# The third layer of a four-layer kernel: maxima and sums of eight heads in one transposed block, second scores five steps behind the first, and the last layer's weights loaded after it

## The chip, the cores and the metric

The kernel runs on one core of a Trainium2 chip. The metric is the device time of one launch in microseconds (us), given as the median of several runs. Lower is better.

## What is computed

Four layers run one after the other on x of shape (16, 256, 128): 16 batches of 256 tokens of 128 features. Each layer normalises x and adds an attention branch and a feed-forward branch to it. The layers are counted from 0, as in the code, so the third layer is "layer 2", and it is the one that is changed:

```python
xn = _layernorm(x, axis=-1)
x = x + _L2_attn_ref(xn, ...) + _L2_ffn_ref(xn, ...)

def _L2_attn_ref(hidden_states, Wq, Wk, Wv, Wf, bf, Wo):     # nh = 16 heads of d = 8
    ...
    def _forgetting_attn(q, k, v, g):
        scores = jnp.einsum('bqhd,bkhd->bhqk', q, k) * scale
        gc = jnp.cumsum(g, axis=1).transpose(0, 2, 1)
        scores = scores + gc[:, :, :, None] - gc[:, :, None, :]
        ...
        scores = jnp.where(causal, scores, -jnp.inf)
        probs = jax.nn.softmax(scores.astype(jnp.float32), axis=-1).astype(q.dtype)
        return jnp.einsum('bhqk,bkhd->bqhd', probs, v)
    ...
    f = jax.nn.log_sigmoid((hidden_states @ Wf.T + bf).astype(jnp.float32))
    o_fwd = _forgetting_attn(q, k, v, f)
    o_bwd = flip(_forgetting_attn(flip(q), flip(k), flip(v), flip(f)))
    o = jnp.concatenate([o_fwd.reshape(B, T, H), o_bwd.reshape(B, T, H)], axis=-1)
    return o @ Wo.T
```

So the attention branch has 16 heads of 8 features and is done twice, forward and backward in time. I call this the wide attention. The feed-forward branch `_L2_ffn_ref` is a small transformer of depth 2: per depth a shift of tokens, a projection to queries, keys and values, l2 norms and a rotation of queries and keys, local attention in windows of 64 (8 heads of 64 features), and a feed-forward part with a Gelu. Layer 3 is linear attention beside a mixture of experts; only the loading of its weights is changed.

## The kernel before

**Rounds and steps.** Layer 2 works on one batch at a time in a software pipeline. A *round* has 24 steps (`ROUND`, line 1455): steps 0 to 15 each hold one pair of wide heads, steps 16 to 23 each hold one pair of local heads (four pairs for each depth). Since 16 heads in two directions make 32, they are 16 pairs. Four heads of one direction (two pairs) are a *group*. The table `BESIDE` (line 1464) names the other work of each step, some of it for the batch ahead or behind. There are 13 full rounds ("body") and six with part of the work at the ends; 16 rounds in all have wide work.

**What a wide pair goes through.** TensorE multiplies queries by keys (`scores`, line 1810), after writing the causal mask into the bank with small matmuls (`pe_masks`, line 245). These *first scores* serve only to find the row maxima, which VectorE reduces in two halves (`dve_max_two`, lines 276 and 277) into the tile `tops`. Once a group's maxima are there, TensorE transposes the tops (line 1905), and VectorE subtracts the transposed maxima from the queries of the group (`queries_less_maxima`, line 2256) into `qm`. TensorE then forms the scores again, transposed and already less the maxima (*second scores*, in the same function, from `qm` and `kT`); ScalarE takes their exponential (line 2078) into `probsT`; TensorE multiplies by the values of four heads, with a column of ones for the sums (`pe_values_four`, line 268); ScalarE copies that to `sumsT` (line 2091); TensorE transposes it (line 1877); and VectorE divides by the sums (`normalised`, lines 2230 and 2233). At the end of the round `wide_o` transposes the result of each direction and `wide_out` projects it.

**Lags.** Second scores of pair j run at step j + 3, so in steps 3 to 18. The tops of group g are transposed at step 2g + 2, its values run at step 2g + 5 and its sums are transposed at step 2g + 6. So tops take the even steps 2 to 16, values the odd steps 5 to 19, and sums the even steps 6 to 20.

**Banks.** PSUM is dealt out in rings (class `Ring`, line 1547). Ring A has one buffer of two banks for first scores, ring B one buffer of two banks for second scores, ring C two banks for maxima, values, sums and the local products, ring G two banks for everything else. `fill` makes TensorE wait until the reader has taken the last use of that bank. So the masks of a step's first scores wait until VectorE has reduced those of the step before. The local pairs in steps 16 to 23 use A or B, by the string `LOCAL_BANKS` (line 1459).

**Order on each engine.** There is no scheduler: each engine walks the steps in a fixed order. On TensorE a step runs `scores`, `maxima`, `weighted` (values, sums, local values), `turned` (transposes of local probabilities), and then the step's row of `BESIDE` (line 2024). ScalarE casts the wide queries of the batch ahead in `wide_q` (four instructions, line 2121), and keys in `wide_k`, into `qT` and `kT`.

**Weights of layer 3.** They have their own place in SBUF, held from before layer 2 on (`hold(ctx, 3)`, line 2952). SP issues their loads at the start of layer 2 (`g.issue_last_loads(sp)`, line 1762; the issuing line is 2928). In layer 3 all engines wait for them at the start (`g.wait_layer(..., 3)`).

## Time and profile before

| what | value |
|---|---|
| median of 3 runs | 2804.76 us |
| lowest and highest run | 2801.93 and 2811.17 us |
| span of the profiled execution | 2799.8 us |
| TensorE (PE) busy in it | 2430.5 us, 87% |
| VectorE (DVE) busy | 1929.2 us, 69% |
| ScalarE (ACT) busy | 1681.0 us, 60% |
| GpSimd (POOL) busy | 943.5 us, 34% |

The profile is of one execution. Its span is 5.0 us below the median of the runs. Layer 2 lies between about 663 us, where SP issues the loads of layer 3's weights, and 2196 us, where VectorE's first instructions of layer 3 stand. A busy share over the whole span mixes four layers, so the layer is read from stretches and timelines of its own. In a timeline a row is one instruction, or several like it in a row ("x16"); a bracket at its end gives the idle time of the engine just before and what ended it.

### The profile page before, as it was taken

Reading aid. Unit: us, or ns where it says so; the run is one execution under the profiler, and the core shown is the slowest. Engines: PE = TensorE matmul, PEld = TensorE weight load, DVE = VectorE, ACT = ScalarE, POOL = GpSimd, SP = SyncE. Lnnn points to the kernel's source line nnn. Section 1 sums busy time; section 2 is a strip of 40 time slices with the busy share of each in tenths; the row PEclk is TensorE's granted clock in tenths of the full one; section 3 lists DMA queues with packets and bytes.
Section 4 is the critical chain, followed back from the end, with each engine's and each line's share of the span. In section 5 each row is a group of like instructions: output and inputs, shape, how many; then the busy total and the mean of one; then the engine's idle time right before and its main releaser. Section 6 shows DMA issues by size and latency. Waiting matters only on the chain. (4 is left out here: it accounts for less than half of the span.)

```text
span 2799.8 us, 76539 instructions
## 1 busy us (share of the span) xinstructions
PE 2430.5 (87%) x30232; PEld 1813.6 (65%) x30232; DVE 1929.2 (69%) x5770; ACT 1681.0 (60%) x3663; POOL 943.5 (34%) x948
## 2 busy tenths in 40 slices
PE   6858999996889999999999999999997668999964
PEld 6745677774556666666666666666565548999943
DVE  5556544444567677767677767767664599999988
ACT  3434555553445555555655655555653498999997
POOL 3325200003242444335442444334422172111167
PEclk9959999997899999999999999999998699999997
DMA  7201355552000000000000000000000015666511
GB/s 214 39 13 41 109 157 157 149 157 87 11 15 12 17 10 15 12 17 10 18 15 12 17 10 16 12 15 8 13 14 7 1 52 176 194 201 200 186 43 52
DMA packets 104304, 175.17 MB, mean 63 GB/s; under 512 B 16272, under 2 KB 73744, under 8 KB 103824
## 3 DMA queue, kind: packets, MB, share of 16 engines
q1 hardware_dynamic: 94608, 153.20, 18.3%
q0 software_dynamic: 8192, 16.79, 2.1%
q8 instruction: 246, 4.03, 0.6%
q14 instruction: 106, 0.87, 0.1%
q10 hardware_dynamic: 1152, 0.27, 0.0%
HBM read 130.50 MB, written 26.74 MB: 56 GB/s over the span
## 5 line engine op out<-in xcount | busy, mean ns | idle before, releaser
L2046 POOL TENSOR_TENSOR l_qk_raw<-l_qk_raw,l_rot 128x512 f32<-128x512 f32 x128 | 162.1, 1266 | 659.5 <-DVE l_ssm L2337 656.1
L257 PE MATMUL bank<-l_kT,l_qT 32*128 32x128 f32 (+1 forms) x3072 | 356.9, 351 | 8.5 <-DVE l_qm L1382 7.3
L257 PE MATMUL bank<-l_qm,l_kT 32*128 32x128 f32 (+1 forms) x3072 | 352.4, 348 | 0.0
L2078 ACT ACTIVATE l_probsT<-bank 128x768 f32<-128x768 f32 x256 | 207.6, 811 | 225.4 <-PE bank L257 225.2
L276 DVE TENSOR_REDUCE l_tops<-bank 128x2 f32<-128x256 f32 (+1 forms) x384 | 196.8, 512 | 146.2 <-PE bank L257 144.1
L893 POOL DMA_INDIRECT back<-sorted_y,pos x128 | 125.4, 980 | 378.6 <-DMA sorted_y<-l_y_tile 347.8
L2752 DVE RECIPROCAL l_rden<-l_den 128x256 f32<-128x256 f32 x128 | 223.9, 1749 | 29.0 <-ACT l_den L2663 28.5
L277 DVE TENSOR_REDUCE l_tops<-bank 128x2 f32<-128x512 f32 (+1 forms) x384 | 227.8, 593 | 0.0
L257 PEld LDWEIGHTS bank<-l_kT,l_qT 32*128 32x128 f32 x3072 | 207.0, 191 | 17.5 <-DVE l_qm L1382 9.9
L2047 POOL TENSOR_TENSOR l_rinv<-l_ssm,w_neg_half 128x8 f32<-128x8 f32 x128 | 211.7, 1654 | 0.0
L257 PEld LDWEIGHTS bank<-l_qm,l_kT 32*128 32x128 f32 x3072 | 204.4, 189 | 0.0
L245 PEld LDWEIGHTS bank<-masks 32*128 32x128 bf16 x6144 | 77.2, 93 | 187.9 <-DVE l_tops L277 127.2
L1301 ACT ACTIVATE l_probsT<-bank 128x768 f32<-128x768 f32 x128 | 103.7, 810 | 130.8 <-PE bank L257 130.8
L2589 POOL TENSOR_TENSOR l_attnT<-l_q_feat,l_rden 128x256 f32<-128x256 f32 x104 | 77.1, 741 | 301.8 <-DVE l_rden L2752 296.1
L2331 DVE TENSOR_REDUCE l_ss<-l_sq 128x8 f32<-128x512 f32 x128 | 87.5, 684 | 126.8 <-ACT l_sq L2138 126.5
L245 PE MATMUL bank<-masks 32*128 32x64 bf16 x6144 | 129.2, 192 | 51.4 <-DVE l_tops L277 41.1
L2102 ACT ACTIVATE l_probs<-bank,l_negmax 128x128 f32<-128x128 f32 x512 | 146.4, 379 | 40.1 <-DVE l_negmax L2215 40.1
L886 POOL DMA_INDIRECT sorted_x<-l_xn,pos x128 | 123.8, 967 | 126.8 <-DVE pos L1023 55.3
L268 PE MATMUL bank<-l_probsT,l_vs 128*32 128x256 f32 (+1 forms) x3072 | 165.6, 333 | 0.5 <-ACT l_probsT L1301 0.5
L1969 PE MATMUL bank<-w_qkv,l_hT 128*128 128x512 f32 x256 | 147.7, 661 | 21.1 <-DVE l_rot L2335 17.4
L2085 ACT ACTIVATE l_probs2T<-bank 128x512 f32<-128x512 f32 x128 | 77.2, 603 | 131.9 <-PE bank L1862 131.9
L2215 DVE TENSOR_REDUCE l_negmax<-bank 128x4 f32<-128x512 f32 x128 | 88.0, 688 | 81.9 <-PE bank L1808 81.9
(362 smaller groups left out, 6772.0 us busy)
## 6 DMA issues: line engine op xcount, KB each, us to landing
l_expert<-in_experts SPq DMA_DIRECT2D x72, 768.0 KB, 4.2
l_expert<-in_experts SPq DMA_DIRECT2D x72, 578.0 KB, 3.5
l_x_tile<-sorted_x SPq DMA_DIRECT2D x144, 64.0 KB, 4.1
sorted_y<-l_y_tile SPq DMA_DIRECT2D x144, 64.0 KB, 3.8
l_v_half<-l_v SPq DMA_DIRECT2D x32, 264.0 KB, 3.2
sorted_x<-x_all SPq DMA_DIRECT2D x18, 256.0 KB, 4.2
l_v_half<-l_v SPq DMA_DIRECT2D x32, 132.0 KB, 3.2
l_x<-in_x SPq DMA_DIRECT2D x8, 256.0 KB, 5.1
```

The lines of the kernel that those rows point to most:

```text
L245: pe.matmul(diagonal(bank)[:, :, m * SLOT:(m + 1) * SLOT], mask[rows, m, :], g.eyes[rows, :, :], start=(m == 0), stop=False, skip_group_ch ...
L257: lasts.append(pe.matmul(bank[:, at:at + n * P], lhs[:, c * P:(c + 1) * P], rhs[:, x0 * P:(x0 + n) * P], start=False, stop=(i == 1), skip_ ...
L268: last = pe.matmul(bank[SLOT * j:SLOT * (j + 1), x0 * P:(x0 + n) * P], vs[:, c, h, :], pt[:, j, at:at + n * P], start=(i == 1), stop=(i == ...
L276: dve.tensor_reduce(tops[:, 0, :], two[:, :, 0:s], AX.X, ALU.max)
L277: return dve.tensor_reduce(tops[:, 1, :], two[:, :, s:AW], AX.X, ALU.max)
L893: pool.indirect_dma_start(q.back[:, c % GB, k, :], None, ybuf, bass.IndirectOffsetOnAxis(q.pos[:, k, c:c + 1], 0)).then_inc(gathered[c % G ...
L1969: G.filled(pe.matmul(b[:, :], hT[l][:, c * P:(c + 1) * P], w["qkv2"][:, l, (i // 2) * INNER:(i // 2 + 1) * INNER], start=True, stop=True), ...
L2046: pool.tensor_tensor(whole, whole, rot[:, :], ALU.add).then_inc(rinv_ready[l], 1)
L2047: pool.tensor_tensor(rinv[l][:, i, :], ssm[l][:, i, :], g.neg_half[:, 0:LH], ALU.pow).then_inc(rinv_ready[l], 1)
L2078: Bt.took(act.activation(probsT[:, (j // 2) % 2, 2 * (j % 2):2 * (j % 2) + 2, :], two[:, :, 0:AW], ACT.Exp), rd, use)
L2102: last = act.activation(probs2[:, p % 2, i, c, :], two[:, i, c * P:(c + 1) * P], ACT.Exp, bias=negmax2[:, p % 2, i, c:c + 1])
L2752: dve.reciprocal(rden[:, n % 3, :], den[:, n % 2, :]).then_inc(rden_ready, 1)
```

## The change

**Eight heads in a block.** Two groups of one direction make an *octet*. The tile `tops` now holds the maxima of two groups in two neighbouring rows of each 32-row slot, so one pair of transposes serves eight heads. They stand at steps 4, 8, 12 and 16. VectorE then makes `qm` for both groups with two instructions that multiply the transposed block by a mask column (-1 in one row of the slot, 0 elsewhere) and add the queries. The values of an octet (`pe_values_eight`) go into one bank, 32 matmuls instead of twice 16 in two steps, at steps 9, 13, 17 and 21; its sums are copied and transposed once, at steps 10, 14, 18 and 22, and one normalisation serves eight heads. The columns of the value weight and the rows of the output weight are put in the matching order (`octet_heads`).

**Second scores five steps behind.** The second scores of pair j run at step j + 5, in steps 5 to 20. Local pairs of steps 16 to 20 use ring A, that of step 21 ring B, 22 A and 23 B. `wide_o` of the second direction moves from step 22 to step 23, and `wide_out` from step 23 to step 0 of the next round, where it waits for all earlier uses of ring G. `kT` and `vs` get two buffers, `probsT` three, `qm` four tiles. ScalarE waits for the last maxima before it casts the next queries, since `qm` is made of `qT`.

**Last weights.** The place for layer 3's weights is taken after layer 2 has given its own back. SP issues their loads at the start of layer 3, before its tile loop; only the router's weight (`gate3`) is loaded with those of layer 2. The waits for them move behind the ranking on TensorE, behind the norm on ScalarE, and behind the statistics on VectorE.

On TensorE, from the end of step 19 to the scores of step 20 of a full round. The first three rows are `wide_k` and `wide_v`; lines 1799 and 1808 are the local scores, line 1877 the transposes of sums, line 1894 the local values. Before:

```order
L1939 MATMUL bank<-w_ident,l2_cums 128x128 x4
L1943 MATMUL bank<-l2_xnT,w_k2 128x256 x2
L1949 MATMUL bank<-w_v2w,l2_xnT 128x128 x2
L1799 MATMUL bank<-masks16,ident16 64x256 x4
L1808 MATMUL bank<-l2_qkT1 64x64 x2
L1808 MATMUL bank<-l2_qkT1 64x128 x6
L1877 MATMUL bank<-w_ident,l2_sumsT 128x128 x2
L1894 MATMUL bank<-l2_v2_half0,l2_probs2T 64x66
```

The same place after, where lines 248 and 260 are masks and second scores:

```order
L1981 MATMUL bank<-w_ident,l2_cums 128x128 x4
L1985 MATMUL bank<-l2_xnT,w_k2 128x256 x2
L1991 MATMUL bank<-w_v2w,l2_xnT 128x128 x2
L248 MATMUL bank<-masks16 128x2x32 x8
L260 MATMUL bank<-l2_qm,l2_kT 128x128 x2
L260 MATMUL bank<-l2_qm,l2_kT 128x256 x2
L1839 MATMUL bank<-masks16,ident16 64x256 x4
L1848 MATMUL bank<-l2_qkT1 64x64 x2
L1848 MATMUL bank<-l2_qkT1 64x128 x6
L1936 MATMUL bank<-l2_v2_half0,l2_probs2T 64x66
```

Second scores now stand ahead of the local scores of step 20, and the transposes of the sums are gone from there.

On ScalarE, steps 20 and 21: the copy of turned local probabilities (2085, after: 2128), the exponentials of a local pair (2102, 2145) and the cast of the queries (2121, 2166). Before:

```order
L2085 ACTIVATE l2_probs2T<-bank 128x512
L2102 ACTIVATE l2_probs2<-bank,l2_negmax2 128x128 x4
L2121 ACTIVATE l2_qT<-bank,w_slots 128x2x256 x4
L2085 ACTIVATE l2_probs2T<-bank 128x512
L2102 ACTIVATE l2_probs2<-bank,l2_negmax2 128x128 x4
```

After:

```order
L2122 ACTIVATE l2_probsT<-bank 128x768
L2128 ACTIVATE l2_probs2T<-bank 128x512
L2145 ACTIVATE l2_probs2<-bank,l2_negmax2 128x128 x4
L2166 ACTIVATE l2_qT<-bank,w_slots 128x2x256 x4
L2134 ACTIVATE l2_sumsT<-bank 128x256
L2128 ACTIVATE l2_probs2T<-bank 128x512
```

An exponential of second scores (2122) stands ahead in step 20, and the copy of the last octet's sums (2134) right behind the cast.

On TensorE, step 5 and the start of step 6. Before (245 masks, 257 scores, 268 values, 1788 transposes of local queries and keys, 1975 a projection, 1905 tops):

```order
L268 MATMUL bank<-l_probsT,l_vs 32x256 x4
L268 MATMUL bank<-l_probsT,l_vs 32x128 x4
L1788 MATMUL bank<-w_ident,l_qk_raw 128x128 x4
L1975 MATMUL bank<-w_qkv,l_hT 128x512
L245 MATMUL bank<-masks 128x2x32 x16
L257 MATMUL bank<-l_kT,l_qT 128x128 x2
L257 MATMUL bank<-l_qm,l_kT 128x128 x2
L257 MATMUL bank<-l_kT,l_qT 128x256 x2
L257 MATMUL bank<-l_qm,l_kT 128x256 x2
L1905 MATMUL bank<-w_ident,l_tops 128x128 x2
L1877 MATMUL bank<-w_ident,l_sumsT 128x128 x2
```

After:

```order
L1828 MATMUL bank<-w_ident,l_qk_raw 128x128 x4
L2018 MATMUL bank<-w_qkv,l_hT 128x512
L248 MATMUL bank<-masks 128x2x32 x16
L260 MATMUL bank<-l_kT,l_qT 128x128 x2
L260 MATMUL bank<-l_qm,l_kT 128x128 x2
L260 MATMUL bank<-l_kT,l_qT 128x256 x2
L260 MATMUL bank<-l_qm,l_kT 128x256 x2
L1828 MATMUL bank<-w_ident,l_qk_raw 128x128 x4
L1828 MATMUL bank<-w_ident,l_xn 128x128 x2
```

The values and the transposes of tops and sums are gone from these two steps; what is left beside the scores is the work for the local heads.

The diff, cut to what the steps above touch:

```diff
+def pe_values_eight(pe, bank, vs, pt_of, way):
+    for k in range(2):
+        for i in (1, 0):
+            n, at, c, x0 = placed(way["parts_t"])[i]
+            for j in range(GH):
+                first = (2 * j + k) * SLOT - k * HALF
+                last = pe.matmul(bank[SLOT * j:SLOT * (j + 1), x0 * P:(x0 + n) * P], vs[:, c, first:first + SLOT],
+                                 pt_of(k)[:, j, at:at + n * P], start=(k == 0 and i == 1), stop=(k == 1 and i == 0),
+                                 skip_group_check=True)
...
-LOCAL_BANKS = dict(zip(ROUND[WPAIRS:], "AAABABAB"))
+LOCAL_BANKS = dict(zip(ROUND[WPAIRS:], "AAAAABAB"))
+LAG = 5
+OCTETS = WPAIRS // 4
+MAXIMA_AT = {4 * o + 4: o for o in range(OCTETS)}
+SECOND_AT = {j + LAG: j for j in range(WPAIRS)}
+VALUES_AT = {4 * o + 9: o for o in range(OCTETS)}
+SUMS_AT = {4 * o + 10: o for o in range(OCTETS)}
...
-    0: [('shift', 0), ('qk_t', 0, 0)],
+    0: [('wide_out',), ('shift', 0), ('qk_t', 0, 0)],
...
-    22: [('wide_o', 1), ('o', 0, 1), ('qk', 0, 3)],
-    23: [('out', 0), ('wide_out',)],
+    22: [('o', 0, 1), ('qk', 0, 3)],
+    23: [('out', 0), ('wide_o', 1)],
...
-    if item[0] in ("wide", "wide_o", "wide_out"):
+    if item[0] == "wide_out":
+        return "front"
+    if item[0] in ("wide", "wide_o"):
         return "wide"
...
-        qm = sb("qm", [P, S])
-        kT = sb("kT", [P, NT, S])
-        vs = sb("vs", [P, NC, NH, SLOT])
+        qm = sb("qm", [P, 2, 2, S])
+        kT = sb("kT", [P, 2, NT, S])
+        vs = sb("vs", [P, 2, NC, NH * SLOT])
         tops = sb("tops", [P, 2, NC, GH, SLOT])
-        probsT = sb("probsT", [P, 2, GH, AW])
+        probsT = sb("probsT", [P, 3, GH, AW])
...
-                        C.wait_taken(pe, rd, ("maxima", v[1] // 2))
+                        made_in = rd if second_stream(v[1]) == "wide" else previous(rd)
+                        C.wait_taken(pe, made_in, ("maxima", v[1] // 4))
...
-                            gi = use[1]
-                            Bt.wait_taken(pe, rd, ("wide", 2 * gi + 1))
+                            o, n = use[1], batch(rd, octet_stream(use[1]))
+                            Bt.wait_taken(pe, rd, ("wide", 4 * o + 3))
                             b = C.fill(pe, rd, use)
-                            h = GH * (gi % GROUPS)
-                            C.filled(pe_values_four(pe, b, vs, probsT[:, gi % 2, :, :], (FORWARD, BACKWARD)[gi // GROUPS],
-                                                    range(h, h + GH)), rd, use)
+                            heads = slice(o % 2 * OCTET * SLOT, (o % 2 + 1) * OCTET * SLOT)
+                            C.filled(pe_values_eight(pe, b, vs[:, n % 2, :, heads], lambda k: probs_of(n, 2 * o + k),
+                                                     (FORWARD, BACKWARD)[o // 2]), rd, use)
...
-                            A.wait_taken(pe, rd, ("wide", 2 * use[1] + 1))
+                            A.wait_taken(pe, rd, ("wide", 4 * use[1] + 3))
...
                     elif name == "wide_o":
-                        C.wait_taken(pe, rd, ("sums", GROUPS * (of[0] + 1) - 1))
+                        C.wait_taken(pe, rd, ("sums", 2 * of[0] + 1))
                         transposes(item, [on[:, of[0], c, :] for c in range(NC)])
                     elif name == "wide_out":
-                        b = G.fill(pe, rd, item, [("wide_o", y) for y in range(WAYS)])
+                        G.wait_earlier(pe, rd)
+                        b = G.fill(pe, rd, item)
                         for c in range(NC):
...
                         if use[0] == "wide":
                             two = Bt.read(act, rd, use)
                             j = use[1]
-                            Bt.took(act.activation(probsT[:, (j // 2) % 2, 2 * (j % 2):2 * (j % 2) + 2, :], two[:, :, 0:AW],
-                                                   ACT.Exp), rd, use)
+                            probs = probs_of(batch(rd, second_stream(j)), j // 2)
+                            Bt.took(act.activation(probs[:, 2 * (j % 2):2 * (j % 2) + 2, :], two[:, :, 0:AW], ACT.Exp), rd, use)
...
                     elif name == "wide_q":
+                        if "wide" in KINDS[rd[0]]:
+                            C.wait_taken(act, rd, ("maxima", OCTETS - 1))
                         b = G.read(act, rd, item)
...
-            dve.memset(vs[:, :, :, DH:SLOT], 0.0)
+            slots = vs[:, :, :, :].rearrange("p i c (h s) -> p (i c h) s", s=SLOT)
+            dve.memset(slots[:, :, DH:SLOT], 0.0)
...
-                            y, gi = use[1] // GROUPS, use[1] % GROUPS
+                            o = use[1]
                             b = C.read(dve, rd, use)
-                            C.took(dve.tensor_tensor(qm[:, :], qT[:, y, gi, :], b[:, 0:S], ALU.subtract), rd, use)
+                            for k in range(2):
+                                last = dve.scalar_tensor_tensor(out=qm[:, o % 2, k, :], in0=b[:, 0:S],
+                                                                scalar=g.slots[:, LESS + k:LESS + k + 1],
+                                                                in1=qT[:, o // 2, 2 * (o % 2) + k, :], op0=ALU.mult, op1=ALU.add)
+                            C.took(last, rd, use)
...
-            g.wait_layer(pe, 3)
+            g.wait_layer(pe, 2)
...
             rank_pe(pe, g, q, s, w["gate3"], turn_banks, logit_banks)
+            g.wait_layer(pe, 3)
...
-            g.wait_layer(act, 3)
             ch, made = Count(act, act_chain), {}
             norm_act(act, g, q, s, turn_banks)
+            g.wait_layer(act, 3)
+            act.wait_ge(setup_done, 1)
...
+            g.issue_last_loads(sp)
             tiles_sync(sp, q, s, experts, xbuf, ybuf, sent, s.down_full)
...
-            g.wait_layer(dve, 3)
             ch = Count(dve, dve_chain)
             dve.memset(neg_one[:, :], -1.0)
             dve.memset(eps[:, :], 1e-6)
+            stats_dve(dve, g, q, s, ch)
+            g.wait_layer(dve, 3)
             dve.tensor_scalar(bq_one[:, :], w["bq3"][:, :], 1.0, None, ALU.add)
             dve.tensor_scalar(neg_bk[:, :], w["bk3"][:, :], -1.0, None, ALU.mult)
             dve.tensor_scalar(neg_bq[:, :], w["bq3"][:, :], -1.0, None, ALU.mult)
             ch(dve.tensor_scalar(bk_one[:, :], w["bk3"][:, :], 1.0, None, ALU.add))
-
-            stats_dve(dve, g, q, s, ch)
+            dve.memset(q.pad[:, :], 0.0).then_inc(setup_done, 1)
...
-        "gate3": (3, [P, E]), "q3": (3, [P, FB * P]), "k3": (3, [P, FB * P]), "v3": (3, [P, FB * P]),
+        "gate3": (2, [P, E]), "q3": (3, [P, FB * P]), "k3": (3, [P, FB * P]), "v3": (3, [P, FB * P]),
...
-        hold(ctx, 3)
         if 2 in PHASES:
             layer2(nc, g, B, ybuf)
             g.sorting.next_layer()
+        hold(ctx, 3)
```

## Rows read from the trace of the kernel before

**Rows 1.** the profile page, part 1: engine, busy us, share of the span, instructions.

```profile
PE 2430.5 (87%) x30232; PEld 1813.6 (65%) x30232; DVE 1929.2 (69%) x5770; ACT 1681.0 (60%) x3663; POOL 943.5 (34%) x948
```

**Rows 2.** busy time by stretch: window, length, each engine's busy us, PEclk, DMA, GB/s.

```profile
1080.00:1170.00 90.00, 83.40 (x1214) 57.01 (x1202) 64.79 (x200) 51.70 (x107) 37.33 (x31) 1.00 0.06 14
```

**Rows 3.** groups by line, 1200 to 2000 us: busy us, mean ns | idle.

```profile
L2256 DVE TENSOR_TENSOR l_qm<-l_qT,bank 128x256 f32<-128x256 f32 x71 | 29.1, 410 | 0.0
...
L2121 ACT ACTIVATE l_qT<-bank,w_slots 128x512 f32<-128x512 f32 x36 | 25.3, 816 | 0.0
L2362 DVE SCALAR_TENSOR_TENSOR l_hidT<-bank,w_bup,l_gg 128x256 f32<-128x256 f32 x54 | 25.3, 482 | 37.5 <-ACT l_gg L2158 37.5
```

**Rows 4.** timeline of PE, one round: start, length, operation [wait before].

```profile
1317.28 0.29 PE L245 MATMUL bank<-masks 32*128 32x64 bf16 x8
...
1318.24 0.44 PE L1905 MATMUL bank<-w_ident,l_tops 128*128 128x128 f32 x2
...
1322.62 0.29 PE L245 MATMUL bank<-masks 32*128 32x64 bf16 x16
...
1326.45 0.86 PE L268 MATMUL bank<-l_probsT,l_vs 128*32 128x256 f32 x16
1327.23 0.66 PE L1788 MATMUL bank<-w_ident,l_qk_raw 128*128 128x128 f32 x4
...
1328.68 0.29 PE L245 MATMUL bank<-masks 32*128 32x64 bf16 x16
...
1329.65 0.44 PE L1905 MATMUL bank<-w_ident,l_tops 128*128 128x128 f32 x2
1329.92 0.38 PE L1877 MATMUL bank<-w_ident,l_sumsT 128*128 128x128 f32 x2
1330.14 0.60 PE L1788 MATMUL bank<-w_ident,l_qk_raw 128*128 128x128 f32 x4
...
1330.89 0.30 PE L245 MATMUL bank<-masks 32*128 32x64 bf16 x16
...
1333.76 0.29 PE L245 MATMUL bank<-masks 32*128 32x64 bf16 x16
...
1355.57 0.29 PE L245 MATMUL bank<-masks 32*128 32x64 bf16 x16 [1.52 <-DVE l_tops L277]
...
1359.69 0.30 PE L245 MATMUL bank<-masks 32*128 32x64 bf16 x16 [0.17 <-DVE l_tops L277]
...
1372.17 0.29 PE L245 MATMUL bank<-masks 32*128 32x64 bf16 x8
...
1373.13 0.30 PE L1799 MATMUL bank<-masks,ident 64*64 64x256 bf16 x4
```

**Rows 5.** timeline of DVE (VectorE), the same columns, in step 5.

```profile
1327.84 0.68 DVE L277 TENSOR_REDUCE l_tops<-bank 128x2 f32<-128x512 f32 x1
```

**Rows 6.** timeline of ACT (ScalarE), in step 21.

```profile
1390.30 2.81 ACT L2121 ACTIVATE l_qT<-bank,w_slots 128x512 f32<-128x512 f32 x4
```

**Rows 7.** timeline of PE, in step 21.

```profile
1393.25 0.41 PE L1788 MATMUL bank<-w_ident,l_on 128*128 128x128 f32 x2 [1.31 <-ACT l_qT L2121]
```

**Rows 8.** timeline of DVE, at the setup of layer 2.

```profile
664.78 0.70 DVE L2186 MEMSET l_vs<- 128x768 f32 x1
```

**Rows 9.** timeline of SP's queue, at the same place.

```profile
663.62 0.42 SPq L2928 DMA_DIRECT2D w_q<-in_q  x1
...
667.52 0.45 SPq L2928 DMA_DIRECT2D w_bout<-in_bout  x1
```

**Rows 10.** transfers issued from 600 to 780 us: KB each, us to landing.

```profile
w_v<-in_v SPq DMA_DIRECT2D x1, 512.0 KB, 5.8
```

**Rows 11.** timeline of DVE, at the start of layer 3.

```profile
2196.05 0.06 DVE L2723 MEMSET l_neg_one<- 128x1 f32 x1 [0.45 <-PEq L1610]
...
2205.24 0.30 DVE L953 TENSOR_SCALAR l_var<-l_mean_var 128x4 f32<-128x4 f32 x2
2214.56 0.29 DVE L963 COPY l_logits<-bank 128x128 f32<-128x128 f32 x1 [9.02 <-PE bank L853]
```

82 lines of the change are left out of this document (49 added, 33 removed).

## The prediction

> **What bounds the kernel now.** The page comes first: TensorE is busy for 87% of the span, VectorE for 69%, ScalarE for 60% [rows 1]. The change sits in layer 2, so the next view is the busy time by stretch. A stretch of 90 us in its middle has TensorE busy for 83.4 us, VectorE for 64.8 and ScalarE for 51.7, at a granted clock of 1.00, which is the level of 2.4 GHz [rows 2]. The queries are cast 36 times in 800 us, four casts to a round [rows 3], so a round takes about 89 us; the stretch of 90 us is about one round. TensorE is the fullest engine, but it is not free-running: 6.6 of those 90 us it is idle [rows 2], and the timeline of a round shows such idle time in brackets, with the engine and tile that ended it; ahead of step 13 it is 1.52 us on `l_tops`, VectorE's row maxima [rows 4]. A row of masks (L245) opens a step: 1317.28 is step 2, 1322.62 step 4, 1328.68, 1330.89 and 1333.76 steps 6 to 8, 1355.57 and 1359.69 steps 13 and 14, 1372.17 step 17.
>
> Those waits have one cause, and the reader should look for it before counting work. Ring A has a single buffer. Step t+1 may not start its masks until VectorE has reduced step t's scores. Scores take 0.97 us, then come two reductions, and in step 5 the second one ends at 1328.52 [rows 5] and the masks of step 6 start at 1328.68 [rows 4]. A step with little other work therefore lasts about 2.2 us whatever TensorE has left to do (step 6: 1328.68 to 1330.89). I call this **the loop**. Taking work off a step near that length gives nothing, and adding work to a full step costs all of it.
>
> **The change, part by part, in one full round** (13 of the 16 rounds with wide work are full).
>
> *Transposes.* The maxima are transposed four times instead of eight, and so are the sums. Back to back a pair takes 0.27 us for maxima (1329.65 to 1329.92) and 0.22 us for sums (1329.92 to 1330.14) [rows 4]. Four of each: -1.96 us of TensorE.
>
> *Second scores.* They ran in steps 3 to 18, now in 5 to 20. A step with first scores alone takes 0.96 us (step 2), a step with both 0.97 (step 6), a step with second scores alone 0.96 (step 17) [rows 4]: the two use different row groups and lie side by side, so in steps 3 and 4 their going saves nothing, and in steps 19 and 20 they stand alone and cost 0.96 each: +1.92. So TensorE's work stays as it was (-0.04), and the question is only where it now stands.
> The Trainium skill's page "TensorE: Matmul & The Clock Gate", section "Measured speedup vs the span model", gives 3.07 times, not 4, for four row tiles at once. By it, as an estimate, a step with all four groups would take 0.96 x 4 / 3.07 = 1.25 us, two such steps fewer would save 0.6, and the sum below would be 26 us instead of 35. The row (0.97 against 0.96) speaks against that, and I go by it.
>
> *Work taken from steps that the loop or VectorE sets.* Values of a group take 0.78 us (1326.45 to 1327.23) [rows 4] and move from steps 5, 7, 11, 15, 19 to 9, 13, 17, 21. Steps 5 to 7 lose 0.78 + 0.49 + 0.78 = 2.05 us. From step 4 to step 8 is 11.14 us now [rows 4]. There VectorE's step 4 gets two scalar_tensor_tensor for one subtraction: by the nearest rows 0.48 each against 0.41 [rows 3], +0.5 us, so step 4 to step 6 grows from 6.06 to 6.55; steps 6 and 7 then stand on the loop, 2.2 each. Together 10.95: 0.2 gained, 1.85 lost. Step 2 is already at the loop and step 8 is set by the Gelu chain on ScalarE: 0.27 + 0.22 removed, 0.05 gained, 0.44 lost. At the end of step 12 TensorE waits 1.52 us for the maxima, because VectorE is in the local queries' rotation; step 14's masks wait only 0.17 [rows 4], so step 13 is full and pays its added 0.78 in whole, plus 0.3 because its second scores now wait for two subtractions. Steps 10 to 16 otherwise lose 2.56 us of work, and VectorE's chain of the same steps gives back about 1.5 (an estimate between 0, all VectorE, and 2.56, all TensorE; I take the middle, as the waits of 1.52 and 0.17 stand side by side there): 1.05 lost. Sum: 1.85 + 0.44 + 0.3 + 1.05 = **+3.65**.
> The page "VectorE: DVE Perf Modes" of the skill, section on the TRN2 errata, prices any PSUM operand as (120 + 256) / 0.96 = 392 ns, the subtraction and its successor alike. By it step 4 would grow by 0.3 instead of 0.5 and the sum would be some 3 us lower; the rows (410 and 482 ns) differ, and I take them.
>
> *Work that falls into waits.* In step 21 wide_o waits 1.31 us until ScalarE has cast the queries, which takes 2.81 us from 1390.30 [rows 6, 7]. Now values (1.56 us) lie ahead of it; but they share ring C's two banks, and the transposes of the local probabilities need the bank that ScalarE frees by copying the sums, and that copy stands behind the cast on ScalarE. So a wait of some 1.0 us takes the place of 1.31, and 0.5 of the 1.56 is hidden. Steps 19 and 20 also hide part of their 0.96: 0.35 behind VectorE's rotation, 0.6 because the sums are gone from step 20. Step 3 no longer waits for the subtraction (0.2). Steps 18, 22, 23 and 0 lose 0.35, as the normalised octet is longer and local transposes wait for it. Net **-1.3**. wide_out moves from step 23 to step 0 with its addition on VectorE: the same work. It waits for all earlier uses of ring G; behind it stand the shift and the local transposes, and step 0's scores, local values and transposes (some 2 us) cover it. The new wait of ScalarE on the last maxima ends four steps earlier and costs nothing. ScalarE's copies of sums halve; it is not the bound.
>
> Per round: -0.04 + 3.65 - 1.3 = **+2.3**; I take 2.2. The three rounds at the ends of layer 2 have less work beside the loop and so gain no more from removal; I take the same for them: 16 x 2.2 = 35.2 us.
>
> *Setup and late weights.* The memset of vs doubles, 0.70 us more at the start [rows 8]. Eight loads move from layer 2's SP queue to layer 3's, ahead of the tile loop, which needs nothing until routing is done. Issue takes 4.35 us (663.62 to 667.97) and the slowest of the four large ones lands 5.8 us after its issue [rows 9, 10]: all there 10.2 us after layer 3 starts. Its first users are VectorE, which after its statistics (2205.54) sits idle for 9.02 us until 2214.56 [rows 11], and TensorE still later. Layer 3 starts at 2196.05 [rows 11], so the cover is 18 us; 8 are spare. If it were gone, the stall is the excess alone. Four small instructions leave the front of VectorE's chain and one memset of a pad joins them; I count them as nothing. Together +0.7.
>
> Against the profiled execution: 2799.8 + 35.2 + 0.7 = 2835.7. The median of the runs (2804.76) lies 5.0 us above that span, so **2841 us**.
>
> **The rivals.**
> *The removals come off (faster).* If VectorE keeps ahead in steps 5 to 16, the 3.65 us vanish and a round is 1.3 shorter: 16 x -1.3 = -21, 2784 us. For it: VectorE is idle for 28% of the stretch. Against: its idle time lies in the late steps, and the handover of 0.16 us at step 6 shows that there it is not ahead. It decides at the loop: steps 6 and 7 must fall clearly below 2.2 us. 0.16.
> *Half of it (no change).* If steps 10 to 16 give back all they lose and steps 5 to 8 half, a round is +0.3 to +0.6, 16 x 0.45 = +7: 2812 us, inside the 0.3% (8.4 us) that a measurement of this kernel can tell from no change. 0.16.
> *A longer chain in steps 19 to 22 (slower still).* Five local pairs now use ring A in a row, each released by ScalarE's four exponentials, and second probabilities go ahead of them. If that adds a wait of 1.1 in steps 19 and 20 each, a round is +4.4: 2875 us. Against it: before, the same succession in steps 16 to 18 shows no such wait among the large ones. 0.08.
> *Late weights uncovered.* They would need 18 us instead of 10; twice the time is 20.4, so +2: inside the forecast's own spread. 0.02, put with the forecast.
> *The change does not do what it says.* The order shows four tops transposes per round, so no chance.
>
> **How the numbers follow.** Forecast 0.60, faster rival 0.16, no change 0.16, longer chain 0.08. The forecast's own spread is 1 to 3.3 us per round, +16 to +53 (2821 to 2858). The range takes in the no-change rival, reaches down to the upper third of the faster one's own spread, and up halfway to the longer chain: 2793 to 2866. Faster by over 0.3%: 0.16 and a little of the middle case, 0.17. Within: 0.15. Slower: 0.68.
>
> **What would show it.** Right: TensorE's busy time in a round nearly unchanged, its idle time up by 2 us; second scores alone in steps 19 and 20 at 0.96 each; steps 6 and 7 at 2.2 us; waits on l_tops longer in total; a wait on the copy of the sums behind the cast in step 21; no wait at layer 3's start. Wrong: a both step dearer than an alone step, steps 6 and 7 shorter than the loop, or a round under 90 us.

## The result and the profile after

| | before | after |
|---|---|---|
| median of 4 runs | 2803.99 us | 2876.46 us (2874.38 to 2878.02) |
| ratio | 1 | 1.0252, 95% interval 1.0237 to 1.0267 |
| span of the profiled execution | 2799.8 us | 2876.2 us |
| start of layer 3 on VectorE | 2196.05 us | 2270.76 us |

The changed kernel is 72 us slower, and the forecast was 36 us slower: the sign was right, the size half, and the time lies above the range. Of the 76.4 us between the two profiled spans, 74.7 lie ahead of layer 3, that is in layer 2, and 1.7 behind.

Page, part 1 of the changed kernel, as in [rows 1]:

```profile
PE 2427.6 (84%) x29976; PEld 1814.7 (63%) x29976; DVE 1922.0 (67%) x5579; ACT 1652.6 (57%) x3599; POOL 944.8 (33%) x948
```

TensorE's busy time is 2.9 us less than before, in a span that is 76 us longer. So the time went into waits. The busy time by stretch shows two kinds of round; the columns are those of [rows 2]. The first line is a usual round, the second the only one of the 13 full rounds that is clearly shorter, and the last three follow one place in the usual round, step 13:

```profile
1247.38:1342.68 95.30, 83.92 (x1187) 57.64 (x1186) 64.36 (x188) 49.82 (x102) 37.41 (x32) 0.98 0.06 13
1437.99:1531.87 93.88, 82.28 (x1188) 56.81 (x1188) 65.00 (x188) 49.82 (x102) 37.41 (x32) 1.00 0.05 13
1291.00:1293.50 2.50, 1.38 (x36) 0.87 (x40) 2.50 (x7) 0.05 (x1) 2.50 (x2) 1.00 0.00 0
1293.50:1297.00 3.50, 3.50 (x34) 1.97 (x27) 2.21 (x6) 1.14 (x2) 3.31 (x4) 0.52 0.00 0
1297.00:1300.50 3.50, 2.80 (x38) 1.26 (x38) 2.22 (x6) 2.01 (x3) 1.89 (x3) 0.99 0.00 0
```

The third column from the end is the granted clock. In step 13 it is 1.00 up to 1293.5, then 0.52 for 3.5 us, which is the level of 1.2 GHz, and then 0.99. It falls there in 12 of the 13 full rounds. In the kernel before the stretch of [rows 2] stands at 1.00, and a round there takes 90.0 us; the fall is in two of its 13 full rounds, which take 91.58 and 91.44 us. The timeline of TensorE shows what it did there and in the steps that the prediction named:

```profile
1265.35 0.30 PE L248 MATMUL bank<-masks 32*128 32x64 bf16 x16 [1.07 <-DVE l_tops L294]
...
1267.50 0.29 PE L248 MATMUL bank<-masks 32*128 32x64 bf16 x16 [0.32 <-DVE l_tops L294]
...
1269.66 0.29 PE L248 MATMUL bank<-masks 32*128 32x64 bf16 x16 [0.32 <-DVE l_tops L294]
...
1288.88 1.02 PE L2012 MATMUL bank<-w_qkv,l_hT 128*128 128x512 f32 x2
1291.64 0.29 PE L248 MATMUL bank<-masks 32*128 32x64 bf16 x16 [1.73 <-DVE l_tops L294]
1292.42 0.38 PE L260 MATMUL bank<-l_kT,l_qT 32*128 32x128 f32 x2 [0.48 <-DVE l_qm L2304]
...
1293.29 2.51 PE L284 MATMUL bank<-l_probsT,l_vs 128*32 128x256 f32 x32
1295.72 1.77 PE L2012 MATMUL bank<-w_qkv,l_hT 128*128 128x512 f32 x2
1297.32 1.02 PE L2018 MATMUL bank<-w_qkv,l_hT 128*128 128x512 f32 x2
1298.28 0.29 PE L248 MATMUL bank<-masks 32*128 32x64 bf16 x16
...
1300.38 1.10 PE L2012 MATMUL bank<-w_qkv,l_hT 128*128 128x512 f32 x2 [0.70 <-DVE l_rot L2386]
...
1304.36 1.10 PE L2012 MATMUL bank<-w_qkv,l_hT 128*128 128x512 f32 x2 [1.49 <-DVE l_rot L2386]
...
1330.19 1.51 PE L284 MATMUL bank<-l_probsT,l_vs 128*32 128x256 f32 x32
1333.48 0.63 PE L1904 MATMUL bank<-w_ident,l_probs 128*128 128x128 f32 x4 [1.16 <-ACT l_sumsT L2134]
```

Ahead of step 13 TensorE waits 1.73 us for the maxima (1.52 before, [rows 4]) and then, after the masks, 0.48 us for the queries less their maxima. Right behind it the values of the octet take 2.51 us instead of the 1.51 that the same 32 matmuls take at 1330.19, and the projection 1.77 us instead of 1.02. After that TensorE waits for `l_rot`, VectorE's rotation, in steps 14 and 15.

The short round has the same two waits at its step 13, and there the clock holds:

```profile
1482.26 0.29 PE L248 MATMUL bank<-masks 32*128 32x64 bf16 x16 [1.73 <-DVE l_tops L294]
...
1482.50:1486.00 3.50, 3.02 (x58) 1.85 (x51) 3.50 (x9) 1.19 (x2) 3.31 (x4) 1.00 0.00 0
```

So the waits alone do not decide whether a round has the fall. VectorE itself stood idle shortly before its rotation:

```profile
1298.28 0.69 DVE L2382 TENSOR_REDUCE l_ss<-l_sq 128x8 f32<-128x512 f32 x1 [2.57 <-ACT l_sq L2184]
...
2270.76 0.06 DVE L2777 MEMSET l_neg_one<- 128x1 f32 x1 [0.42 <-PEq L1646]
...
2279.55 0.28 DVE L970 TENSOR_SCALAR l_var<-l_mean_var 128x4 f32<-128x4 f32 x2
...
2288.78 0.29 DVE L980 COPY l_logits<-bank 128x128 f32<-128x128 f32 x1 [8.53 <-PE bank L870]
```

The first of these rows of VectorE's timeline is the key to what follows: it waited 2.57 us for the squares of step 13's projection. The other three are the start of layer 3, beside [rows 11]: the logits come 18.0 us after its first instruction, before 18.5. The late weights cost nothing there.

**Where in the round the time went.** The table has the length of steps, from one row of masks to the next in TensorE's timeline, as means over full rounds of one kind (before: six rounds with the clock at 1.00; after: seven in which it falls). The other columns are experiments, told below.

| steps | before | after | e1_busy | e10_last13 | e11_split | e14_o8 |
|---|---|---|---|---|---|---|
| 0 | 3.23 | 4.29 | 4.29 | 4.29 | 4.29 | 3.50 |
| 1 to 4 | 10.36 | 10.12 | 10.12 | 10.12 | 10.12 | 10.73 |
| 5 to 7 | 8.28 | 7.87 | 7.87 | 7.87 | 7.88 | 8.71 |
| 8 | 8.64 | 8.65 | 8.64 | 8.64 | 8.65 | 8.90 |
| 9 to 11 | 9.17 | 9.34 | 9.34 | 9.34 | 9.34 | 10.17 |
| 12 to 16 | 20.60 | 23.49 | 22.08 | 20.83 | 20.84 | 20.83 |
| 17 to 20 | 17.39 | 18.37 | 18.36 | 18.36 | 18.37 | 16.26 |
| 21 | 4.03 | 5.17 | 5.17 | 5.18 | 4.45 | 4.02 |
| 22, 23 | 8.29 | 7.99 | 8.00 | 7.99 | 8.00 | 6.84 |
| round | 89.99 | 95.29 | 93.87 | 92.62 | 91.93 | 89.95 |

A round is 5.3 us longer, and 2.9 of them lie in steps 12 to 16. The other 2.4 are spread over the steps that the prediction named.

### The profile page after: what moved, and what is told of

Read it like the earlier page. It is cut to its first block and busy times, and to the rows that moved or that the text cites. A ratio compares the mean times of both kernels' runs of the same rounds, so it can differ in the third digit from the quotient of the medians.

```text
span 2876.2 us, 75657 instructions
## 1 busy us (share of the span) xinstructions
PE 2427.6 (84%) x29976; PEld 1814.7 (63%) x29976; DVE 1922.0 (67%) x5579; ACT 1652.6 (57%) x3599; POOL 944.8 (33%) x948
## 5 line engine op out<-in xcount | busy, mean ns | idle before, releaser
L248 PE MATMUL bank<-masks 32*128 32x64 bf16 x6144 | 138.1, 192 | 80.6 <-DVE l_tops L294 73.0
L2128 ACT ACTIVATE l_probs2T<-bank 128x512 f32<-128x512 f32 x128 | 76.4, 597 | 120.5 <-PE bank L1904 120.5
L2184 ACT ACTIVATE l_sq<-bank 128x512 f32<-128x512 f32 x128 | 77.1, 602 | 106.9 <-PE bank L2012 106.8
```

The costliest lines, as they stand in the source:

```text
L248: pe.matmul(diagonal(bank)[:, :, m * SLOT:(m + 1) * SLOT], mask[rows, m, :], g.eyes[rows, :, :], start=(m == 0), stop=False, skip_group_ch ...
```

## The experiments

**Theory A**: the wait ahead of step 13 lets TensorE's clock fall, and the slow stretch is what was missed. **Theory B**, later split into **D** and **E**: the order of work in step 13 (D), or VectorE's own longer work (E), is what was missed. **Theory C**: the clock falls because of the octet's value matmuls themselves. The code below is cut; "..." marks what is left out.

### e1_busy: TensorE kept at work in the wait

```diff
+BUSY = 5
...
+                    if t == 13 and held(rd, "B", t):
+                        spare = Bt.fill(pe, rd, held(rd, "B", t)[0])
+                        for k in range(BUSY):
+                            pe.matmul(spare[:, k % 2, 0:S], g.ident[:, :], kT[:, batch(rd, "wide") % 2, 0, :], start=True,
+                                      stop=True, skip_group_check=True)
```

> The changed kernel, with five matmuls of 128x256 in step 13 put ahead of the wait for the row maxima; they write into ring B's free bank, which the masks then overwrite, so nothing of the result depends on them. In the changed kernel the granted clock falls to 0.50 (the level of 1.2 GHz) for about 3.4 us in step 13, in 11 of 12 stretches of 100 us, right behind TensorE's wait of 1.73 us there; the values of that step then take 2.51 us instead of 1.51. Theory A (the wait lets the clock fall, and the slow 3.4 us are lost and push VectorE's rotation later): clock 1.00 throughout, a round 1.7 to 2.7 us shorter, 2833 to 2849 us. Theory B (the values stand ahead of the projection that VectorE's rotation needs, and the clock is a side effect): clock may rise, time stays within 6 us of 2876. Theory C (the clock falls because of the 32 matmuls of the values themselves): clock falls as before, 2876 us or more.

Measured: 2858.35 us, ratio to before 1.0198 (1.0180 to 1.0216), so 18 us less than the changed kernel. The clock stays at 1.00, in every stretch of 100 us from 800 to 2100. Timeline of TensorE:

```profile
1279.84 1.02 PE L2018 MATMUL bank<-w_qkv,l_hT 128*128 128x512 f32 x2
1280.70 2.33 PE L1859 MATMUL bank<-l_kT,w_ident 128*128 128x256 f32 x10
1282.95 0.30 PE L248 MATMUL bank<-masks 32*128 32x64 bf16 x16
...
1284.24 1.51 PE L284 MATMUL bank<-l_probsT,l_vs 128*32 128x256 f32 x32
1285.67 1.12 PE L2018 MATMUL bank<-w_qkv,l_hT 128*128 128x512 f32 x2
```

and busy time by stretch at the same place:

```profile
1283.00:1286.50 3.50, 3.38 (x67) 2.05 (x67) 3.50 (x8) 1.19 (x2) 3.32 (x3) 1.00 0.02 5
```

The values take 1.51 us again. The added matmuls write nothing that is used, so what they change is that TensorE works in the wait: without the wait the clock does not fall in any full round (theory A, and not C, as the octet's values are still there). But the price of the fall is 1.4 us a round (95.29 against 93.87), less than the 1.7 to 2.7 expected. The added matmuls end late, so that step 12 takes 4.36 us instead of 4.00, but this costs nothing here: the changed kernel's own round in which the clock holds takes 93.88 us. Steps 12 to 16 stay 1.5 us above before, so A is not all.

### e8_before_four: the same wait made longer in the kernel before

```diff
-                            C.took(dve.tensor_tensor(qm[:, :], qT[:, y, gi, :], b[:, 0:S], ALU.subtract), rd, use)
+                            parts = 4 if use[1] == 5 else 1
+                            for k in range(parts):
+                                cut = slice(k * S // parts, (k + 1) * S // parts)
+                                last = dve.tensor_tensor(qm[:, cut], qT[:, y, gi, cut], b[:, cut], ALU.subtract)
+                            C.took(last, rd, use)
```

> The kernel before, with the subtraction of the transposed maxima in step 12 done in four pieces of 64 columns instead of one of 256, so that VectorE frees the queries some 0.4 us later and TensorE waits that much longer in step 13. Theory A (the clock falls behind a TensorE wait that is only a little longer than the 1.52 us of the kernel before): the clock falls in nearly every round instead of in about one of four, and a round grows by 1.5 to 2.5 us: 2826 to 2844 us. Without a clock effect the added 0.4 us is all: 2804 to 2812 us.

Measured: 2815.92 us, ratio 1.0050 (1.0033 to 1.0066). Timeline of TensorE, step 13:

```profile
1270.16 0.29 PE L245 MATMUL bank<-masks 32*128 32x64 bf16 x16 [1.51 <-DVE l_tops L277]
...
1270.68 0.38 PE L257 MATMUL bank<-l_kT,l_qT 32*128 32x128 f32 x2 [0.22 <-DVE l_qm L2259]
...
1271.67 1.51 PE L268 MATMUL bank<-l_probsT,l_vs 128*32 128x256 f32 x16
```

and the stretch:

```profile
1271.50:1275.00 3.50, 3.50 (x23) 1.55 (x20) 2.73 (x7) 1.19 (x2) 3.32 (x4) 0.53 0.02 5
```

A second wait of 0.22 us behind the first of 1.51 brings the fall into ten of the 13 full rounds, where the kernel before has it in two. A usual round with it takes 91.90 us, 1.9 more than 89.99; the three rounds without it, with the same two waits, take 90.1. So the kernel before stood close to the fall, and this small addition tips most of its rounds. The median rose by 14 us, less than the 22 expected at least and more than the second case had: eight more rounds with the fall, at 1.9 us each, are 15 us.

### e2_v12 and e2b_before_v12: useful work in the wait

```diff
-    12: [('qk', 1, 0)],
-    13: [('qk', 1, 1), ('v', 1, 0)],
+    12: [('qk', 1, 0), ('v', 1, 0)],
+    13: [('qk', 1, 1)],
```

> The changed kernel, with the projection of the second depth's values, first half (1.02 us of TensorE), moved from step 13 to step 12, where TensorE waits 1.73 us for the row maxima. Theory A (the wait lets the clock fall): most of the wait is filled with work that is needed anyway, the clock stays at 1.00, and a round loses the 1.7 to 2.7 us of the slow stretch and up to 0.7 us of the wait: 2822 to 2849 us. Theory B (order of the values and the projection): the rotation's projection comes 0 to 1 us earlier after the values than now only by what stands ahead of it, so 2870 to 2880 us.

> The kernel before, with the same move of the projection from step 13 to step 12. It is the control for the same edit in the changed kernel. Theory A: it removes the falls of the clock that the kernel before shows in some three of twelve stretches and fills part of the 1.52 us wait: 0.3 to 1.2 us a round, 2785 to 2800 us. If VectorE's rotation alone sets these steps, 2801 to 2808 us.

Theory A's times were missed in both, and in the kernel before the other case too. In the changed kernel: 2870.28 us, ratio 1.0235 (1.0217 to 1.0254), at the edge of theory B's case. The clock no longer falls in step 13, and 11 of the 13 full rounds take 93.9 to 94.1 us, as in e1_busy. But it now falls in other steps. In five of the 11 that is a fall as short as before, in step 15, and costs only some 0.15 us there. In the other two rounds it is longer (10 and 17 us), and these take 96.7 and 100.0 us. A stretch of the longest:

```profile
930.00:940.00 10.00, 10.00 (x65) 5.81 (x65) 5.76 (x15) 4.92 (x12) 7.01 (x6) 0.50 0.00 0
```

What sets off these falls was not found. In the kernel before: 2820.62 us, ratio 1.0062 (1.0044 to 1.0080), 18 us slower instead of faster, with the clock at 1.00 and a round of 91.46 us. The timeline of TensorE there has these waits:

```profile
1363.13 1.10 PE L1975 MATMUL bank<-w_qkv,l_hT 128*128 128x512 f32 x2 [0.60 <-DVE l_rot L2335]
...
1366.66 1.13 PE L1969 MATMUL bank<-w_qkv,l_hT 128*128 128x512 f32 x2 [0.57 <-DVE l_rot L2335]
...
1374.98 1.10 PE L1969 MATMUL bank<-w_qkv,l_hT 128*128 128x512 f32 x2 [0.66 <-DVE l_rot L2335]
```

Ring G has two banks in turn. The moved projection takes the bank that the next one would have had, and the projections behind it now wait for a rotation to free theirs. That the turn of the banks is the cause was argued from these rows and not tried alone.

### e10_last13 and e10b_last13_only: the projection ahead of the values

```diff
+                    if t == 13:
+                        for item in beside(rd, t):
+                            do(item)
+                        weighted(t)
+                        continue
```

The same order is set on ScalarE. 

> The kernel of e1_busy, and in step 13 the two projections stand ahead of the octet's values on TensorE (and their square and copy ahead of the copy of the sums on ScalarE). In e1_busy the clock stays at 1.00 and a round is 93.87 us (2858.35 us in all), but steps 12 to 16 together still take 22.07 us against 20.83 before, and VectorE waits 0.93 us for the square of step 13's projection, for which it did not wait before. Theory D (the values ahead of the projection delay the projection, the square and with them VectorE's rotation): the wait goes, steps 12 to 16 fall by 0.9 to 1.3 us, 2836 to 2845 us. Theory E (VectorE's own added work, the second scalar_tensor_tensor of 0.45 us in steps 12 and 16, is what lengthens these steps): steps 12 to 16 keep 21.8 to 22.1 us, 2853 to 2860 us.

> The changed kernel with the same order in step 13, but without the added matmuls of e1_busy. The wait ahead of step 13 stays, so the clock should fall there as in the changed kernel; the slow 3.4 us then hit the projections. Theory D: 0.9 to 1.3 us a round less than the changed kernel, if the fall of the clock costs the same 1.25 us: 2855 to 2864 us. Theory E: 2871 to 2880 us.

e10_last13 keeps the matmuls of e1_busy: 2845.22 us, ratio 1.0135 (1.0112 to 1.0159), a round 92.62, steps 12 to 16 at 20.83. The row of VectorE's timeline for step 13's squares (first fence: the kernel before, second: e1_busy, third: e10_last13):

```profile
1359.56 0.67 DVE L2331 TENSOR_REDUCE l_ss<-l_sq 128x8 f32<-128x512 f32 x1
```

```profile
1287.59 0.69 DVE L2388 TENSOR_REDUCE l_ss<-l_sq 128x8 f32<-128x512 f32 x1 [0.93 <-ACT l_sq L2190]
```

```profile
1379.68 0.67 DVE L2398 TENSOR_REDUCE l_ss<-l_sq 128x8 f32<-128x512 f32 x1
```

TensorE's timeline in e10_last13:

```profile
1377.34 1.13 PE L2018 MATMUL bank<-w_qkv,l_hT 128*128 128x512 f32 x2
1378.32 1.13 PE L2024 MATMUL bank<-w_qkv,l_hT 128*128 128x512 f32 x2
1379.38 1.51 PE L284 MATMUL bank<-l_probsT,l_vs 128*32 128x256 f32 x32
```

The wait of 0.93 us is gone, as in the kernel before, and the round is 1.25 us shorter: theory D. VectorE's second scalar_tensor_tensor is still there, so E falls. The clock is at 1.00 in 12 of the 13 full rounds; in the profiled execution it fell once, for 6.8 us in another step, and that round took 96.8 us. Without the added matmuls (e10b_last13_only: 2849.78 us, ratio 1.0161, 1.0144 to 1.0178) the clock falls in step 13 in four of 13 rounds, which usually take 94.24 instead of 92.62. The two waits of 1.73 and 0.48 us are still there in all 13, so the fall came less often than in the changed kernel at the same waits, and the time is below the 2855 expected. Why it came less often was not found.

### e3_values14: the values a step later

```diff
-VALUES_AT = {4 * o + 9: o for o in range(OCTETS)}
-SUMS_AT = {4 * o + 10: o for o in range(OCTETS)}
+VALUES_AT = {9: 0, 14: 1, 17: 2, 21: 3}
+SUMS_AT = {10: 0, 15: 1, 18: 2, 22: 3}
```

> The changed kernel with the values of the second octet in step 14 instead of 13, and its sums in 15 instead of 14. Step 13 then has no values at all. If the values in step 13 are what delays VectorE's rotation (theory D), step 13's delay goes, but step 14's projection is delayed instead, where VectorE was behind anyway: a gain of 0.3 to 1.2 us a round, 2857 to 2871 us. The wait ahead of step 13 is not touched, so the clock falls as in the changed kernel. If the place of the values does not matter: 2872 to 2880 us.

Measured: 2872.75 us, ratio 1.0248 (1.0231 to 1.0265), which can't be told from the changed kernel's 1.0252: the time of the second case. But the clock holds in none of the 13 full rounds. The first line is step 13 of a round at 1244.16, the other two are steps 13 and 14 of one at 1432.12:

```profile
1288.66:1292.16 3.50, 3.02 (x26) 1.78 (x19) 3.50 (x9) 0.81 (x1) 3.32 (x4) 0.54 0.00 0
1476.62:1480.12 3.50, 3.02 (x26) 1.78 (x19) 3.50 (x9) 0.81 (x1) 3.31 (x4) 0.51 0.00 0
1480.12:1483.62 3.50, 3.50 (x35) 1.44 (x33) 2.33 (x6) 1.19 (x2) 3.38 (x3) 0.52 0.00 0
```

In six rounds the clock is low for some 3.4 us, and they take 93.9 to 94.4 us, some 1.3 less than a round of the changed kernel with a fall as long. In the other seven it is low for some 6.8 us, and they take 95.4 to 95.6. So the time of the second case does not show that the place of the values does not matter: the longer falls hide what the move gains. What it would gain with the clock held was not measured, and the reading of the order within the step rests on e10_last13.

### e7_less: the price of second scores that stand alone

```diff
-SECOND_AT = {j + LAG: j for j in range(WPAIRS)}
+SECOND_AT = {j + LAG: j for j in range(WPAIRS - 2)}
...
-                            Bt.wait_taken(pe, rd, ("wide", 4 * o + 3))
+                            Bt.wait_taken(pe, rd, ("wide", min(4 * o + 3, WPAIRS - 3)))
```

The kernel leaves out the second scores of the last two pairs, so its result is not that of the layer.

> The changed kernel without the second scores of the last two pairs (steps 19 and 20) and their exponentials: that part of the computation is left out. It gives the price of second scores that stand alone in late steps. The prediction had 0.95 us of their 1.92 us on the path: 16 x 0.95 = 15, so 2861 us. A rival: step 19 takes 4.99 us in both kernels and step 20 3.49 before and 3.70 after, so only about 0.2 us a round are on the path, 2872 to 2876 us.

Measured: 2850.22 us, below both cases, ratio 1.0160 (1.0135 to 1.0186). The clock also falls in fewer rounds (five of 13, at the same waits in step 13), so the rounds in which it holds are compared: 92.91 against 93.88 us, 0.97 less, all of it in steps 17 to 20 (17.41 against 18.37). Step 20 falls from 3.70 to 2.74; step 19 gives 0.49 and step 18 takes 0.48 more. So one of the two stands on the path whole and the other is hidden. The rival's 0.2 us was too little.

### e6_before_late: the late weights alone

The parts of the diff on `hold`, `issue_last_loads`, `gate3` and the waits, in the kernel before. 

> The kernel before, with the loads of layer 3's weights issued at the start of layer 3 and the waits moved behind the statistics, the ranking and the norm; nothing else is changed. The prediction counted them as hidden: 2800 to 2806 us. If the loads or the wait come on the path of layer 3, 1.5 to 10 us more.

Measured: 2802.01 us, ratio 0.9993 (0.9984 to 1.0003). They are hidden.

### e11_split and e12_split_out5: two places of the forecast

On ScalarE the copy of the sums goes between the second and the third cast of the queries (e11_split); then also `wide_out` from step 0 to step 5 (e12_split_out5).

> The kernel of e10_last13, and ScalarE copies the last octet's sums between the second and the third of its four casts of the queries, instead of behind the fourth. In the changed kernel TensorE waits 1.16 us in step 21 for that copy, which ends at 1333.4 while the values were ready at about 1331.7. If the copy's place behind the cast is what it waits for, the wait goes and a round is 0.7 to 1.1 us shorter than e10_last13 (92.62 us): 2827 to 2834 us. A rival: the values themselves (1.5 us ahead of the transposes) set the step, or the queries' later cast makes the next user of its bank wait: 0 to 0.3 us, 2840 to 2846 us.

> The kernel of e11_split, and wide_out (1.06 us of TensorE) moves from step 0, where it stands on a full step, to step 5, behind which TensorE waits 1.07 us for the row maxima. If step 0 is full and step 6 waits for VectorE, a round is 0.6 to 1.0 us shorter than e11_split: 10 to 16 us less than that run. If wide_out's addition on VectorE (0.42 us) delays the maxima of step 6 by as much, 0.4 to 0.6 us.

e11_split: 2833.98 us, ratio 1.0105 (1.0088 to 1.0122), a round 91.93. ScalarE's timeline:

```profile
1315.11 1.48 ACT L2179 ACTIVATE l_qT<-bank,w_slots 128x512 f32<-128x512 f32 x2
1316.62 0.38 ACT L2145 ACTIVATE l_sumsT<-bank 128x256 f32<-128x256 f32 x1
1316.90 1.44 ACT L2179 ACTIVATE l_qT<-bank,w_slots 128x512 f32<-128x512 f32 x2
```

The copy no longer stands behind the whole cast, and step 21 takes 4.45 instead of 5.18. e12_split_out5: 2837.69 us, no gain: step 0 falls to 3.23, but steps 1, 5 and 6 grow by as much (0.58, 0.08, 0.38). Both cases of its expectation had too much. Why step 1 grows was not traced.

### e13_wrap, e14_o8, e15_o8_o19: the octets with the late work moved

The last octet's second scores go beside the first scores of the next round (steps 1 to 4), its values into step 5 and its sums into 6; from e10_last13 on:

```diff
+SECOND_AT = {(j + LAG if j < 12 else j - 11): j for j in range(WPAIRS)}
+VALUES_AT = {9: 0, 13: 1, 17: 2, 5: 3}
+SUMS_AT = {10: 0, 14: 1, 18: 2, 6: 3}
```

`wide_o` of the second direction stands in step 7 (e13_wrap) or at the head of step 8 (e14_o8), `wide_out` in step 9; in e15_o8_o19 `wide_o` of the first direction also stands ahead of `wide_k` in step 19.

> The kernel of e10_last13, and the last octet's second scores go beside the first scores of the next round, in steps 1 to 4 (values in 5, sums in 6, wide_o of that direction in 7, wide_out in 9). No second scores are then alone in steps 17 to 20, the values leave step 21 and wide_out leaves step 0. By rows of the changed kernel: steps 17 to 20 lose 1.0 to 2.4 us (e7_less: 0.98 for two of them), step 21 1.1, steps 22 and 23 0.5, step 0 1.06; step 5 gains 0.5 (1.5 us of values in a wait of 1.07), step 6 and 7 0.3 to 1.1 (VectorE's normalisation on the loop), step 9 1.06. Sum -2.4 with a spread of -1.0 to -3.8 from 92.62: a round of 88.8 to 91.6 us, 2785 to 2830 us, the middle 2806 us, about the kernel before.

> The kernel of e13_wrap, and wide_o of the second direction stands at the head of step 8 instead of at the end of step 7. In e13_wrap step 7 takes 3.58 us against 2.16 in the changed kernel, because the 0.3 us of wide_o wait for VectorE's normalisation of the octet of step 6. If that wait is the whole of it, step 7 goes back to 2.2 and step 8 grows by 0.3 to 0.4: a round of 89.5 to 89.9 us, 2788 to 2797 us, below both kernels. If the normalisation itself delays the maxima of step 7 on VectorE, step 7 stays at 2.9 or more and a round at 90.2 or more, 2801 to 2810 us.

> The kernel of e14_o8, and wide_o of the first direction stands ahead of wide_k in step 19 instead of behind the cast of the queries in step 21, where TensorE waits 1.3 us for its bank. If that bank is the wait, step 21 loses 0.7 to 1.3 us and step 19 gains 0.3 at most: 6 to 16 us less than e14_o8. If ScalarE's cast delays the local probabilities of step 21 in any case, no change within 3 us.

e13_wrap: 2809.02 us, ratio 1.0025 (1.0015 to 1.0036), a round 90.69. e14_o8: **2798.68 us, ratio 0.9985 (0.9976 to 0.9994)**, a round of 89.95 us:

```profile
1214.51:1304.45 89.94, 81.35 (x1197) 55.66 (x1197) 64.69 (x188) 50.26 (x102) 37.32 (x32) 1.00 0.06 14
```

With e15_o8_o19 it is the fastest of the kernels measured, 1.5 parts in 1000 below the kernel before, and it does not bring the 2 us less of TensorE's work (81.35, the added matmuls included, against 83.40 in [rows 2]) into the time. Step 7 went from 3.58 to 2.70 and not to 2.2, and the time lies just above the first of its cases, so neither holds in full. e15_o8_o19: 2800.58 us, ratio 0.9985 (0.9975 to 0.9995). Step 21 falls from 4.02 to 2.31, but step 22 grows from 3.17 to 4.70 and step 19 by 0.3: the second case.

### e16_before_busy: the control

The matmuls of e1_busy in the kernel before. 

> The kernel before, with the five added matmuls of e1_busy ahead of step 13. It is the control for them. The kernel before shows the fall of the clock in some three or four of its 16 rounds, and such a round is 1.6 us longer (91.58 against 89.99). If the added matmuls do no more than keep the clock up: 4 to 7 us less than before, 2796 to 2800 us, less 0.35 us a round if they delay the masks as they do in e1_busy (step 12 is 4.35 there against 4.00): 2800 to 2806 us.

Measured: 2806.80 us, ratio 1.0012 (1.0003 to 1.0021), just above the second case. The clock is at 1.00 and a usual round takes 90.24 us (two of the 13 take 91.1 and 91.4, for a reason that was not found). Step 12 grows from 4.00 to 4.57. So the added matmuls bring no gain of their own, and here they cost 0.25 us a round; in e1_busy their gain is the clock's.

## Why the prediction was half right

**Right.** The likeliest case was slower, for the reason given. e10_last13, in which the two causes below are taken out, has a round of 92.62 us, 2.63 above before, where 2.2 were forecast; the run is 42 us above before, where 36 were.
- TensorE's busy time in a round: 82.28 us where the clock holds, against 83.40 before. It did not grow, so the loss is idle time, as said; that it fell by 1.1 was not forecast. Its waits on `l_tops` grew in sum, as said, from 1.69 to 3.77 us in a round.
- The loop: steps 6 and 7 take 2.16 us each and wait 0.32 us for the maxima. Step 4 to step 8 gave back 0.4 of the 2.05 us removed, where 0.2 were forecast.
- Second scores alone in steps 19 and 20: 0.97 us a round by e7_less; 1.92 less the 0.95 said to be hidden is 0.97. But not a part of each is hidden, as forecast: one stands on the path whole, and the other is hidden.
- Step 21: a wait of 1.16 us on the copy of the sums, where 1.0 was forecast, and e11_split shows that it is the place behind the cast.
- The late weights: nothing, by e6_before_late.

That e10_last13 comes so close to the forecast is in part luck: the 1.5 us for VectorE's chain was a middle between two ends, and 2.3 was put down as 2.2. Two small figures are off: 2.56 us of work is 2.54 by the same rows, and in its sentence on the Trainium skill's VectorE figure 0.3 us should be 0.37 (twice 392 less 410 ns). The two instructions take 0.87 us together in the changed kernel, 0.46 more than the subtraction, where 0.5 was forecast.

**The step that failed.** It is the term for steps 10 to 16 under "Work taken from steps that the loop or VectorE sets". It said that step 13 pays its added 0.78 us, plus 0.3, and that VectorE's chain gives back 1.5, "the middle" of two ends: 0.42 less in these steps. They grew by 2.4 us instead (26.5 to 28.9, from the step lengths behind the table). In e10_last13 they take 26.2, 0.25 less than before, near the forecast. Two things were missed:
1. *The clock*, 1.4 us a round. The prediction read 1.00 in [rows 2] and took it as given. It named both waits ahead of the fall: the 1.52 us ahead of step 13 and the 0.3 us of second scores for two subtractions. It counted them as time alone. That the fall needs the wait is shown by e1_busy, and by e8_before_four from the other side; what else decides which rounds have it stays open, as e7_less and e10b_last13_only have it less often at the same waits.
2. *The order in step 13*, 1.25 us a round. The values were priced as TensorE's time in a full step. But behind them stands the projection whose squares VectorE waits for, so the added values stop VectorE's chain, on which steps 12 to 16 hang. Shown by e10_last13; e3_values14 does not settle it, as the clock falls in all its rounds.

Together 2.67 us a round (95.29 less 92.62), in 16 rounds at most 43 us; the miss is 36 us.

The Trainium skill's page "TensorE: Matmul & The Clock Gate" tells in its section "A second HAM failure mode: psum-queue depth-cycling" that short idle times between groups of matmuls, as banks are handed on, can set the clock swinging between its two levels. The rows here agree: waits of 1.73 and 0.48 us, with work on either side, and 0.52 behind them. The page's 3.07 for four row groups, weighed in the prediction, did not show: in step 5, with all four groups, what follows the scores starts 0.96 us after the masks (1261.80 to 1262.76 in the timeline), as behind two groups alone.

**The rivals.** None came true. For no change, steps 10 to 16 had to give back all that they lose; they grew instead. The faster rival needed steps 6 and 7 clearly below 2.2 us: they are at 2.16, on the loop. The longer chain of local pairs in steps 19 and 20 would have given 2875 us, close to the result, but by a mechanism that did not show: steps 17 to 20 grew by 0.98 us, all of it the second scores of e7_less.

## What to carry to other kernels

When work is moved ahead of an instruction in an engine's order, ask who waits for that instruction, and not only whether the engine has room: the values of eight heads ahead of one projection cost 1.25 us a round through another engine, where those of four had stood without a wait. Read the granted clock in short stretches at each of TensorE's longer waits before making one of them longer: a mean of 1.00 can stand right beside the fall, and two rounds in 13 that are some 1.5 us too long are the warning. Merging small operations into larger ones gathers work into fewer steps, so the place of the larger piece decides more than what was saved.
